# Hypergraph convolution kernel on eight cores: the first sample's x moves from SyncE's DMA queue to ScalarE's

### What does this kernel compute?

```
def hypergraph_conv(x, adj, W, b):            # x: [32, 256, 256], adj: [32, 256, 256]
    H = (adj != 0).astype(x.dtype)
    w = adj.reshape(N, -1)[:, :C]             # row 0 of adj
    xw = einsum('ncd,hd->nch', x, W)
    Dn = einsum('nce,ne->nc', H, w);  Dn = where(Dn > 0, 1/Dn, 0)
    Be = H.sum(axis=1);               Be = where(Be > 0, 1/Be, 0)
    m = Be[:, :, None] * einsum('nce,nch->neh', H, xw)
    return Dn[:, :, None] * einsum('nce,neh->nch', H, m) + b

h = relu(hypergraph_conv(x, adj, W1, b1))     # hidden width 512
h = layer_norm(h, gamma, beta)
y = hypergraph_conv(h, adj, W2, b2)           # width 256
out = layernorm(x + (y + x))
```

### Which lines change?

The load of x of the first sample (256 KB) is no longer the second entry of SyncE's list. ScalarE issues it instead, right behind its half of the first adjacency and ahead of the load of its activation table. In SyncE's list the second adjacency, both halves of W1 and all that follows move up by one place. What is computed does not change, nor does any wait.

```
             sp.dma_start(adj_in[:, 0, 0], adj_t[0, :, 0]).then_inc(first_adj_loaded[0], 16)
-            load_x(0)
             load_adj(1)
             load_w1(0)
             load_w1(1)
...
             act.dma_start(adj_in[:, 0, 1], adj_t[0, :, 1]).then_inc(first_adj_loaded[1], 16)
+            act.dma_start(x_in[:, 0], x[0]).then_inc(x_loaded[0], 16)
             act.wait_ge(consts_made, 1)
             act.activation(warm[:], ones[:, 0:1], ACT.Sqrt)
             cut_row0(0)
```

### Where does the old version spend its time?

How to read it: one execution, slowest core, us unless ns; L and a number is a source line. 1 busy time by engine, 2 the same in 40 slices (tenths; PEclk the granted TensorE clock), 3 DMA queues, 4 the chain that set the end, 5 groups by cost and what they waited for, 6 DMA issues and landing times.

```text
span 52.7 us, 1112 instructions; the slowest of 8 cores (52.0 to 52.7 us)
## 1 busy us (share of the span) xinstructions
PE 45.6 (87%) x300; PEld 41.8 (79%) x300; DVE 42.7 (81%) x130; ACT 37.1 (70%) x96; POOL 38.1 (72%) x63
## 2 busy tenths in 40 slices
PE   2999996989999999999999999999999999990000
PEld 2999984777988889988998898999999999970000
DVE  0049298959999999999999969999999694969910
ACT  1917929697989999999999918992535908683400
POOL 5004463789841799999999998899978999978000
PEclk9999999999999999999999999999999999999855
DMA  0597798999930038600880049100690000225271
GB/s 0 115 326 110 233 308 303 281 329 304 265 113 12 6 57 204 143 0 9 161 208 20 0 53 289 56 12 0 106 276 23 0 0 0 104 95 194 92 261 50
DMA packets 5045, 6.75 MB, mean 128 GB/s; under 512 B 560, under 2 KB 3248, under 8 KB 5040
## 3 DMA queue, kind: packets, MB, share of 16 engines
q1 hardware_dynamic: 4176, 5.90, 41.3%
q10 hardware_dynamic: 864, 0.79, 4.4%
HBM read 3.54 MB, written 1.05 MB: 87 GB/s over the span
## 4 chain that ended last, share of the span: by engine, by line
PE 66%; DMA 11%; DVE 7%; ACT 4%; SPq 2%; issue 2%; POOL 2%; DVEq 0%; POOLq 0%
PE s_ps L999 22%; PE z_ps L999 22%; DMA w1t_in<-w1t 11%; PE a_ps L999 8%; PE y_ps L999 8%; PE o_ps L999 4%; DVE skip L825 2%; DVE y_lo L738 2%; DVE skip L842 1%; POOL rstd_o L391 1%; DVE bn_o L830 1%; ACT w1t_hi L492 1%; ACT skip L598 1%; PE o_ps L1090 1%; PE y_ps L1094 1%
## 5 line engine op out<-in xcount | busy, mean ns | idle before, releaser
L366 POOL TENSOR_TENSOR t_lo<-turned,t_hi 128x512 fp32r<-128x512 f32 x8 | 10.4, 1302 | 0.3 <-ACT t_hi L584 0.3
L705 DVE TENSOR_SCALAR_CACHE_REDUCE HT<-adj_in 128x256 fp32r<-128x256 f32 x8 | 3.0, 415 | 3.9 <-DMA adj_in<-adj_t 3.9
L316 POOL TENSOR_TENSOR x_lo<-x_in,x_hi 128x512 fp32r<-128x512 f32 x4 | 5.2, 1295 | 1.4 <-ACT x_hi L484 1.4
L1005 PE MATMUL a_ps<-ones 128*128 128x128 f32 x24 | 5.2, 391 | 1.0 <-POOL HTb_lo L395 1.0
L778 DVE SCALAR_TENSOR_TENSOR pre<-z_ps,dn,b_all 128x512 f32<-128x512 f32 x8 | 5.9, 744 | 0.0
L333 POOL TENSOR_TENSOR skip<-x_in,b_half 128x512 f32<-128x512 f32 x4 | 5.2, 1308 | 0.8 <-ACT b_half L488 0.8
L1005 PEld LDWEIGHTS a_ps<-ones 128*128 128x128 f32 x24 | 4.8, 295 | 1.0 <-POOL HTb_lo L395 1.0
L584 ACT ACTIVATE t_hi<-turned 128x512 fp32r<-128x512 f32 x8 | 5.0, 622 | 0.6 <-DMA turned<-blocks_turned 0.6
L999 PE MATMUL z_ps<-w1t_hi,a_hi 128*128 128x512 f32 x16 | 5.1, 423 | 0.3 <-issue 0.3
L787 DVE STREAM_TRANSPOSE blocks_turned<-hid 128x512 f32<-128x512 f32 x8 | 5.4, 693 | 0.0
L999 PE MATMUL z_ps<-w1t_lo,a_hi 128*128 128x512 f32 x16 | 4.7, 395 | 0.0
(11 more groups left out here) (123 smaller groups left out, 153.8 us busy)
## 6 DMA issues: line engine op xcount, KB each, us to landing
turned<-blocks_turned SPq DMA_DIRECT2D x12, 128.0 KB, 2.7
x_in<-x SPq DMA_DIRECT2D x4, 256.0 KB, 7.9
adj_in<-adj_t SPq DMA_DIRECT2D x3, 256.0 KB, 7.8
out<-skip SPq DMA_DIRECT2D x3, 256.0 KB, 2.1
w_affine<-w2t_gamma_beta SPq DMA_DIRECT2D x1, 516.0 KB, 9.0
w1t_in<-w1t SPq DMA_DIRECT2D x2, 256.0 KB, 6.6
turned<-blocks_turned ACTq DMA_DIRECT2D x4, 128.0 KB, 3.2
b_all<-b_b SPq DMA_DIRECT2D x1, 256.0 KB, 8.0
```

The lines of the kernel that those rows point to most:

```text
L316: pool.tensor_tensor(x_lo[:, n], x_in[:, n], read(x_hi[:, n]), ALU.subtract).then_inc(xlo_made, 1)
L366: pool.tensor_tensor(by_quarter(t_lo[:, n % RING, b]), by_feature(n, b), by_quarter(read(t_hi[:, n % RING, b])), ALU.subtract).then_inc(tl ...
L705: dve.tensor_scalar(HT[:, n, e], adj_in[:, n, e], 0.0, FEW, ALU.not_equal, ALU.add, accum_out=counts[:, n, e:e + 1]).then_inc(ht_made[e], 1)
L1005: pe.matmul(a_ps[:, RING - 1, 0, 0:P], ones[:], ones[:], start=True, stop=True)
```

### How long did it take before?

| | before |
|---|---|
| median time | 54.66 us (54.62 to 54.71, 2 runs) |
| profiled execution, its own time | 54.54 us |
| its span on the slowest core | 52.7 us |
| span of the 8 cores | 52.0 to 52.7 us |
| TensorE matmul busy | 45.6 us (87%) |
| VectorE busy | 42.7 us (81%) |
| GpSimd busy | 38.1 us (72%) |
| ScalarE busy | 37.1 us (70%) |
| DMA's share in the chain that ended last | 11% |

### What was predicted before the run?

The prediction took W1's transfer to bound the first 10 us, with TensorE nearly all the chain after. Landing W1 0.2 to 0.3 us earlier gave 54.66 - 0.25 = 54.4 us, range 53.9 to 55.1.

### Did it help?

Change in run time: +1.5%.

The kernel became slower: 55.34 us median, against 54.47 us for the kernel before on the same chips, ratio 1.0147 with a 95% interval of 1.012 to 1.0175. The forecast was 54.4 us, range 53.9 to 55.1.

The account below looks back on a forecast made before the run.

Parts of the forecast that it names:

- W1 bounds the start: First 10 us: W1's first half, landing at 7.96 us, holds ScalarE and TensorE; issued 0.47 us earlier, lands 0.2-0.3 us earlier.
- Between 5 and 6 us the engines are busy for only 0.48 of the time: DMA engines at 152 GB/s in that window were taken to have room for transfers issued earlier.
- x has 1.1 us of slack: First sample's x landed about 4.2 us, cut at 5.29; sharing the engines, it was expected near 5, still in time.
- ScalarE's extra issue of 0.4 us: Start of ScalarE's list: issuing x there falls before the first adjacency lands and costs nothing.
- The strongest way to the other side: x lands as late as 6.5 us; everything behind waits up to 1.2 us, less 0.3 won at W1: 55.5 us.
- within 2%: Whole kernel: time stays within 2% of the kernel before, chance 0.91; slower by over 2% had 0.06.
- Since ScalarE cuts x before S: First sample on ScalarE: x's cut precedes that of S, so a late x delays everything behind by up to 1.2 us.

### Why was the prediction wrong?

The main cause: on SyncE's queue, x of the first sample ran ahead of the second adjacency and W1; on ScalarE's queue it runs beside them and lands 3.9 to 6.1 us after its issue instead of 3.0 to 4.5. On the slowest core it landed at 7.26 us, where it could be cut at 5.29 before. With all transfers left as they are but nothing waiting for x, the time went back to 0.9995 of the kernel before (0.9945 to 1.0046), from 1.0147; the interval leaves room for a third of the loss by another way. With SyncE's list held until x had landed, x took 2.9 to 4.2 us on the same ScalarE queue.

The landing has two parts, which the windows of each core show. The first is what runs ahead of x or beside it: when x was complete, a core had moved 591 to 788 KB before the change and 933 to 1,118 KB after it (the window from 0 to the landing of x), although the first adjacency and x together are only 524. The second is the rate: after the change one core of each two neighbours had moved only 738 to 762 KB by 6 us, the other 1,020 to 1,068, where all eight had moved 822 to 918 before. The cores on the wrong side of it (1, 2, 5 and 6) are the four slowest of the kernel, at 52.8 to 53.5 us. The first part is there on every core, also on the quick ones, whose x landed 3.9 to 5.0 us after its issue; the second makes it worse on the four that set the time.

Point by point:

- "W1 bounds the start, and an issue 0.47 us earlier brings it 0.2 to 0.3 us forward." The reading of the chain was right for the kernel before, but the gain did not come where it counts. From the issue, the first half of W1 took 5.2 to 5.8 us on the eight cores before and 5.3 to 6.7 us after. On cores 0, 3, 4 and 7 it landed 0.4 to 1.0 us earlier than before. On cores 1, 2, 5 and 6, which set the time, it took 0.8 to 1.2 us longer, more than the 0.47 us gained by the issue: core 6 waited for it until 8.35 us, and cut it at 7.62 before. With x not waited for, the kernel was no faster than before, either, and W1's first half held up its slowest core until 9.40 us.
- "Between 5 and 6 us the engines are busy for only 0.48 of the time, so there is room to be filled." This step failed. By 6 us the eight cores together had moved 7,176 KB instead of 6,990, 2.7% more and no clear gain (two profiles with the transfers of the kernel before differ by 3.5%), and the cores that set the time had moved less. A dip in one core's rate was taken for a lack of issued work.
- "x has 1.1 us of slack, and I expect it near 5 us." This is the step that decides the outcome. The slack was read on one core, the slowest, where x landed 3.0 us after its issue. On cores 0, 2 and 4 of the kernel before it took 4.1 to 4.5 us and was cut at 5.55 to 5.66 us, within 0.3 us of its landing. After the change it landed at 5.1 to 7.3 us; only the luckiest core came near the expected 5.
- "ScalarE's extra issue of 0.4 us falls before the first adjacency lands and costs nothing." This held: on the slowest core ScalarE stood idle for 0.85 us before the first adjacency landed.
- "The strongest way to the other side: x lands at 6.5, everything behind waits up to 1.2 us, 55.5 us." This is what happened, in the main mechanism and nearly in size (55.34 us), but it had been placed outside the range, which ended at 55.1. (Its sum, 54.66 + 1.2 - 0.3, is 55.56.) That the size came so near is luck: x was cut 2.0 us late and not 1.2, nothing was won at W1, and only 0.8 us of the delay reached the end of the span. The difference did stay within 2%, as forecast.
- "Since ScalarE cuts x before S, everything behind waits." Only partly the way. With the cut of x put behind S, S was ready 1.43 us earlier on core 1, and the high part of sample 1's edges 1.26 us earlier (8.80 against 10.06), yet TensorE's first product with W1 began 4.39 us after x's landing instead of 4.58. It is x's own path that counts: 0.64 us on ScalarE, 1.29 us on GpSimd, then the product with x's low part.

How 2 us at the start become 0.8 at the end can be read along the chains of the slowest core before (core 7) and after (core 1). The cut of x is 1.99 us late (7.28 against 5.29). The sums of sample 1 on TensorE are 1.52 us late (10.81 against 9.29): before, TensorE waited 0.52 us there for edges that stood behind W1's cut, and now it waits 0.03. Sample 1's product with x is 1.02 us late (14.81 against 13.79), and the missing 0.5 us lies in the products with W1: before, they began 0.27 us after the sums had ended, just behind the cut of W1's second half, for which ScalarE had waited, and took longer; now they follow at once. From there TensorE has almost no idle time (busy for 28.00 of the 28 us from 15 to 43), and 0.8 us reach the end of the span (53.5 against 52.7).

The Trainium skill, page "DMA: Bandwidth & Descriptors", section "Queues, rings and completion order", has each DMA engine take turns between the queues that have work for it, a packet at a time, while one queue's descriptors are consumed in order. The direction agrees: alone x took 2.9 to 4.2 us and beside SyncE's queue 3.9 to 6.1. So does the size, roughly: counted by queue in the trace of each core, SyncE's queue had moved 325 to 448 KB behind its half of the first adjacency when the last packet of x started, so x's 262 KB were 37 to 45% of what the two queues moved in that time, not far from half. What that leaves open is the rate at which both went.

So it is open why cores differ so. In the kernel before, x took 3.0 or 3.1 us on cores 1, 3, 5 and 7 and 3.6 to 4.5 on 0, 2, 4 and 6. After the change, each two neighbours again had a quicker and a slower one, 3.9 and 6.1, 5.8 and 5.0, 4.6 and 6.1, 5.6 and 4.5 us, and the bytes moved differ likewise. The same split came back in all three further runs where 256 KB ran on each queue at once (732 to 1,062 KB by 6 us with x not waited for, 804 to 1,032 with the second adjacency on ScalarE's queue in x's place, 630 to 966 with x cut behind S). The Trainium skill, page "HBM Reference", section "Specifications (TRN2)", says that two cores share one memory's bandwidth and that a change bound by DMA should be measured with both running. The uneven split would fit that, but no run here had one core of a pair idle. And the total of a pair speaks against a plain lack of bandwidth: after the change each two neighbours together ran at 266 to 428 GB/s in the windows from 4 to 6 us, each core's time counted from its own start, and at 494 to 574 from 6 to 7 us. So the cause stays open.

### What carries over to other kernels?

Treat the place in a queue as a priority: here the load that was needed first was protected by standing ahead of the others in the same queue, and on a second queue it ran beside them and took 0.3 to 3.1 us longer on seven of eight cores. Before a load is moved, look at its landing on every core, not only on the slowest one, since slack on one core is no slack on its neighbour and the worst landing of eight sets the time. With each queue carrying half of the urgent load first, the second queue cost nothing measurable here (1.0018, 0.9971 to 1.0066), and brought nothing either.

### What was not expected of the hardware?

- With 256 KB in flight on each of two queues, neighbouring cores moved unequal amounts, 1,020 to 1,068 KB against 738 to 762 by 6 us, while the sum of all cores was 7,176 KB against 6,990 before.
- The same load of 256 KB, issued at 1.16 or 1.17 us on every core, took from 3.0 to 4.5 us on the eight cores before the change, and from 3.9 to 6.1 after it.
- The rate of the slowest core dipped between 4 and 6 us, to 141 and 152 GB/s before and 111 and 125 after, between windows of 279 to 326 GB/s, with loads issued and not yet landed.
